# Expert scores with the gate weights held in four column groups, and another order around the last mixture's routed blocks

### What does this kernel compute?

```python
def _L0_ffn_ref(x, gate_w, w1, b1, w2, b2, shared_w1, shared_b1, shared_w2, shared_b2):
    logits = xf @ gate_w                                  # 1024 x 8
    top_logits, top_idx = jax.lax.top_k(logits, 2)
    top_gates = jax.nn.softmax(top_logits, axis=-1)
    ...
    h = gelu(jnp.einsum('nd,edh->neh', xf, w1) + b1)      # 8 experts, hidden 128
    out_e = jnp.einsum('neh,ehd->ned', h, w2) + b2
    routed = jnp.einsum('ne,ned->nd', gates, out_e)
    shared = gelu(xf @ shared_w1 + shared_b1) @ shared_w2 + shared_b2
    return (routed + shared).reshape(B, S, D)

def _L3_ffn_ref(hidden_states, router_w, w1, w2, w_gate, w_up, w_down):
    logits = x @ router_w                                 # 1024 x 8
    top_logits, top_indices = jax.lax.top_k(logits, 2)
    scores = jax.nn.softmax(top_logits, axis=-1)
    ...
    for e in range(8):                                    # rows sorted by expert
        g, u = jnp.split(permuted * mask @ w1[e], 2, axis=-1)
        out = out + jnp.where(mask, (jax.nn.silu(g) * u) @ w2[e], 0.0)
    ...
    shared = jax.nn.silu(x @ w_gate) * (x @ w_up) @ w_down
    return (combined + shared).reshape(b, s, h)
```

### What does the change do?

The gate weights, padded on the host from 8 to 32 columns, become the held operand, in one of four groups of 32 columns of the array for each quarter of the tokens; the moving operand is 256 tokens wide. The scores come out turned (expert by token) in one 128x256 tile, are copied to on-chip memory, turned by two transposes and copied again. In the last mixture block 0 is turned ahead of the last shared part of the first half; the last block's second matmuls come ahead of the second unit behind it; the last two blocks' results are stored from SyncE's queue instead of ScalarE's; merges are spread, two tiles a unit, over four shared units; and the output is stored in four pieces of two tiles.

```diff
+LANES, WIDE = 4, 32
+def score_experts(pe, core, GW, bank):
+    for c in range(NC):
+        for j in range(LANES):
+            ins = pe.matmul(core.PS[WIDE * j:WIDE * (j + 1), bank, 0:TOK // LANES], GW[:, c, :],
+                            core.XT[:, c, j * TOK // LANES:(j + 1) * TOK // LANES],
+                            start=(c == 0), stop=(c == NC - 1))
+    return ins
+def turn_scores(pe, core, LW, bank):
+    for i in range(NT // LANES):
+        ins = pe.transpose(core.PS[:, bank, TOK // LANES + i * P:TOK // LANES + (i + 1) * P],
+                           LW[:, i * P:(i + 1) * P], core.identf[:, :])
+    return ins
+def turned_scores(core, bank):
+    return core.PS[:, bank, TOK // LANES:TOK // LANES + NT // LANES * P].rearrange(
+        "p (i j e) -> p i j e", j=LANES, e=WIDE)[:, :, :, 0:8]
...
@@ moe_gelu, tensor
-            for t in range(NT):
-                for c in range(NC):
-                    ins = pe.matmul(core.PS[:, 7, t * E:(t + 1) * E], core.XT[:, c, t * P:(t + 1) * P],
-                                    GW[:, c, :], start=(c == 0), stop=(c == NC - 1))
-            ins.then_inc(logits, 1)
+            score_experts(pe, core, GW, 7).then_inc(logits, 1)
...
+                if u == 0:
+                    pe.wait_ge(lifted, 1)
+                    turn_scores(pe, core, LW, 7).then_inc(l_turned, 1)
...
@@ moe_gelu, vector
-            dve.tensor_copy(L[:, :, :], core.PS[:, 7, 0:NT * E].rearrange("p (t e) -> p t e", e=E)).then_inc(taken, 1)
+            dve.tensor_copy(LW[:, :], core.PS[:, 7, 0:TOK // LANES]).then_inc(lifted, 1)
+            dve.wait_ge(l_turned, 1)
+            dve.tensor_copy(L[:, :, :].rearrange("p (j i) e -> p i j e", j=LANES), turned_scores(core, 7)
+                            ).then_inc(taken, 1)
...
@@ route (dve_choose changes as in moe_gelu)
     def pe_logits(pe):
-        ...
+        score_experts(pe, core, GW, bank).then_inc(logits, 1)
+        pe.wait_ge(lifted, 1)
+        turn_scores(pe, core, LW, bank).then_inc(l_turned, 1)
...
@@ moe_silu, sync
+            for b in range(BLOCKS - LATE, BLOCKS):          # LATE = 2
+                sp.wait_ge(y_out, b + 1)
+                sp.dma_start(ys[b * P:(b + 1) * P, :], YB[:, b % YRING, :]).then_inc(y_stored[b % YRING], 16)
-            for t in range(NT):
-                if t < NT // 2:
-                    sp.wait_ge(merged, 2 * (t + 1))
+            for pair in range(NT // 2):
+                if pair < NT // 4:
+                    sp.wait_ge(merged, 4 * (pair + 1))
                 else:
-                    sp.wait_ge(x_added, t // 2 + 1)
-                sp.dma_start(out[t * P:(t + 1) * P, :], core.X[:, t, :]).then_inc(core.out_stored, 16)
+                    sp.wait_ge(x_added, pair + 1)
+                sp.dma_start(out[2 * pair * P:2 * (pair + 1) * P, :].rearrange("(t p) d -> p t d", p=P),
+                             core.X[:, 2 * pair:2 * pair + 2, :]).then_inc(core.out_stored, 16)
...
@@ moe_silu, tensor
             for n in range(NU + 1):
+                if n == SC + BLOCKS + 1:
+                    go_down(BLOCKS - 1)
                 if n < NU:
                     go_up(n)
...
                 if n == SC - 1:
+                    turn_x(0)
                     shared_part(n)
-                    turn_x(0)
                     turn_x(1)
...
-                if 2 <= n and units[n - 2][0] == "block":
+                if 2 <= n and units[n - 2][0] == "block" and units[n - 2][2] < BLOCKS - 1:
                     go_down(units[n - 2][2])
...
@@ moe_silu, scalar
-                if n >= 3 and units[n - 3][0] == "block":
+                if n >= 3 and units[n - 3][0] == "block" and units[n - 3][2] < BLOCKS - LATE:
...
@@ moe_silu, vector
-                if n == NU - 2:
+                if NU - 5 <= n < NU - 1:
                     dve.wait_ge(x_added, 2)
-                    for t in range(4):
-                        merge(t)
-                if n == NU - 1:
-                    for t in range(4, NT):
+                    for t in (2 * (n - NU + 5), 2 * (n - NU + 5) + 1):
                         merge(t)
...
-        "L0gate": a["L0_ffn_gate_w"], ...
+        "L0gate": wide(a["L0_ffn_gate_w"]), ...
-        "L3router": a["L3_ffn_router_w"], ...
+        "L3router": wide(a["L3_ffn_router_w"]), ...
```

More of the change, by code:

```diff
@@ L1037, in moe_gelu @@
     E, EX = 8, 10
-    logits, taken, vmax, diff, ex, gated, turned, turned_out, up, acted, down, added, biased, completed = (core.sem(n) for n in (
-        "logits", "taken", "vmax", "diff", "ex", "gated", "turned", "turned_out", "up", "acted", "down", "added",
+    logits, lifted, l_turned, taken, vmax, diff, ex, gated, turned, turned_out, up, acted, down, added, biased, completed = (core.sem(n) for n in (
+        "logits", "lifted", "l_turned", "taken", "vmax", "diff", "ex", "gated", "turned", "turned_out", "up", "acted", "down", "added",
         "biased", "completed"))
@@ L1043, in moe_gelu @@
     L = core.sb(ctx, "logit", [P, NT, E], F32)
+    LW = core.sb(ctx, "logit_rows", [P, TOK // LANES], F32)
     M8 = core.sb(ctx, "top", [P, NT, 8], F32)
@@ L1164, in route @@
     E, BLOCKS = 8, slots // P
-    logits, vmax, diff, ex, masked, counted, drawn, made, routed = (core.sem(n) for n in (
-        "logits", "vmax", "diff", "ex", "masked", "counted", "drawn", "made", "routed"))
+    logits, lifted, l_turned, vmax, diff, ex, masked, counted, drawn, made, routed = (core.sem(n) for n in (
+        "logits", "lifted", "l_turned", "vmax", "diff", "ex", "masked", "counted", "drawn", "made", "routed"))
     placed = core.sem("placed")
@@ L1229, in dve_choose @@
         dve.wait_ge(logits, 1)
-        chain(dve.tensor_copy(L[:, :, :], core.PS[:, bank, 0:NT * E].rearrange("p (t e) -> p t e", e=E)))
+        dve.tensor_copy(LW[:, :], core.PS[:, bank, 0:TOK // LANES]).then_inc(lifted, 1)
+        dve.wait_ge(l_turned, 1)
+        chain(dve.tensor_copy(L[:, :, :].rearrange("p (j i) e -> p i j e", j=LANES), turned_scores(core, bank)))
         for t in range(NT):
@@ L1297, in moe_silu @@
     SHARED_BANKS = ((6, 7), (6, 4))
-    XRING, YRING = 4, 3
+    XRING, YRING, LATE = 4, 3, 2
     XB = core.sb(ctx, "block_x", [P, XRING, D], F32)
@@ L1345, in _ @@
                 sp.dma_start(XB[:, b % XRING, :], xs[b * P:(b + 1) * P, :]).then_inc(x_in[b % XRING], 16)
-            for t in range(NT):
-                if t < NT // 2:
-                    sp.wait_ge(merged, 2 * (t + 1))
-                else:
-                    sp.wait_ge(x_added, t // 2 + 1)
-                sp.dma_start(out[t * P:(t + 1) * P, :], core.X[:, t, :]).then_inc(core.out_stored, 16)
-            sp.wait_ge(core.out_stored, 16 * NT)
+            for b in range(BLOCKS - LATE, BLOCKS):
[4 more added lines that the diff above has]
+                    sp.wait_ge(merged, 4 * (pair + 1))
+                else:
+                    sp.wait_ge(x_added, pair + 1)
+                sp.dma_start(out[2 * pair * P:2 * (pair + 1) * P, :].rearrange("(t p) d -> p t d", p=P),
+                             core.X[:, 2 * pair:2 * pair + 2, :]).then_inc(core.out_stored, 16)
+            sp.wait_ge(core.out_stored, 16 * NT // 2)
         @block.tensor
@@ L2592, in layers_kernel @@
         layer_norm(core, [])
-        router = core.sb(ctx, "L3router", [P, NC, 8], F32)
+        router = core.sb(ctx, "L3router", [P, NC, WIDE], F32)
         WD = core.sb(ctx, "L3wd", [P, 8, D], F32)
@@ L2618 @@
     by_group = np.arange(D).reshape(8, 4, 8).transpose(0, 2, 1).ravel()
+    wide = lambda w: np.pad(w, ((0, 0), (0, WIDE - w.shape[1])))
     feature = np.arange(P)
@@ L2627 @@
         "L0WfcT": a["L0_xattn_Wfc"].T, "L0bfc": a["L0_xattn_bfc"],
-        "L0gate": a["L0_ffn_gate_w"], "L0w1": a["L0_ffn_w1"], "L0b1T": a["L0_ffn_b1"].T, "L0w2": a["L0_ffn_w2"],
+        "L0gate": wide(a["L0_ffn_gate_w"]), "L0w1": a["L0_ffn_w1"], "L0b1T": a["L0_ffn_b1"].T, "L0w2": a["L0_ffn_w2"],
         "L0b2": a["L0_ffn_b2"], "L0sw1": a["L0_ffn_shared_w1"], "L0sb1T": a["L0_ffn_shared_b1"].reshape(2, P).T,
@@ L2638 @@
         "L3bvT": l3b[D:].reshape(NC, P).T, "L3bp": a["L3_xattn_bp"],
-        "L3router": a["L3_ffn_router_w"], "L3w1": a["L3_ffn_w1"], "L3w2": a["L3_ffn_w2"],
+        "L3router": wide(a["L3_ffn_router_w"]), "L3w1": a["L3_ffn_w1"], "L3w2": a["L3_ffn_w2"],
         "L3wg": a["L3_ffn_w_gate"], "L3wu": a["L3_ffn_w_up"], "L3wd": a["L3_ffn_w_down"],
```

### Where does the old version spend its time?

The page is one execution under the profiler, slowest core; times in us unless marked ns, Lnnn a source line. Parts: engine busy times, 40 slices in busy tenths (PEclk is TensorE's granted clock), DMA queues, the critical chain, the costliest instruction groups (busy, mean ns, idle before and its releaser), DMA issues. The chain is left out here.

```text
span 1071.6 us, 15390 instructions
## 1 busy us (share of the span) xinstructions
PE 925.5 (86%) x5416; PEld 537.4 (50%) x5416; DVE 618.7 (58%) x1290; ACT 527.6 (49%) x797; POOL 257.3 (24%) x304
## 2 busy tenths in 40 slices
PE   5799988997998548799889768878887999999996
PEld 3344436665587334434346623433445655666663
DVE  4688836445245874735457599999996411211213
ACT  3277773212433665568754159989985212222210
POOL 4011100000000001314532237667773050000022
PEclk9599998998999869989989875565558799999998
DMA  3513301000496004657252447789773021111012
GB/s 120 163 42 83 109 18 45 0 1 25 119 68 70 0 1 126 173 170 130 42 221 40 91 110 157 148 135 223 148 151 67 1 98 35 50 41 44 25 46 87
DMA packets 130794, 91.63 MB, mean 86 GB/s; under 512 B 92890, under 2 KB 119812, under 8 KB 129012
## 3 DMA queue, kind: packets, MB, share of 16 engines
q1 hardware_dynamic: 125822, 83.42, 34.8%
q0 software_dynamic: 1536, 4.20, 1.2%
q10 hardware_dynamic: 3360, 3.04, 0.8%
HBM read 55.50 MB, written 15.86 MB: 67 GB/s over the span
## 5 line engine op out<-in xcount | busy, mean ns | idle before, releaser
L2374 ACT ACTIVATE sb_l_E<-PS,sb_l_NB,sb_L3SQS 128x1024 uint8<-128x1024 f32 x128 | 154.4, 1207 | 18.8 <-DVE sb_l_NB L2423 9.3
L2420 DVE TENSOR_REDUCE sb_l_NM<-PS 128x1 f32<-128x1024 f32 x128 | 155.5, 1214 | 1.9 <-PE PS L2321 1.9
L2321 PE MATMUL PS<-sb_l_K,sb_l_Q 128*128 128x512 bf16 x256 | 125.5, 593 | 31.7 <-ACT sb_l_E L2374 22.0
L2265 POOL CAST sb_l_ET<-sb_l_EP 128x1024 bf16<-128x1024 uint8 x127 | 127.9, 1044 | 58.1 <-DMA sb_l_EP<-sb_l_E 58.1
L630 DVE TENSOR_REDUCE sb_negmax<-PS 128x2 f32<-128x512 f32 x128 | 84.1, 689 | 17.6 <-PE PS L470 17.4
L2331 PEld LDWEIGHTS PS<-sb_L3VI,sb_l_ET 128*128 128x128 bf16 x1024 | 54.4, 112 | 67.7 <-issue 47.1
L1385 PE MATMUL PS<-sb_L3w,sb_block_xT 128*128 x184 | 82.8, 593 | 0.7 <-issue 0.7
L618 ACT ACTIVATE sb_E<-PS 128x1024 f32<-128x1024 f32 x64 | 65.5, 1023 | 29.7 <-PE PS L533 29.6
L940 ACT ACTIVATE sb_E<-PS 128x1024 f32<-128x1024 f32 x64 | 65.3, 1024 | 26.4 <-PE PS L847 22.7
L863 POOL MEMSET sb_rms_eps<- 128x1 f32 x1 | 0.1, 98 | 275.0 <-POOLq L181 275.0
L1497 DVE TENSOR_TENSOR sb_hidden<-sb_hidden,PS 128x512 f32<-128x512 f32 x23 | 15.8, 688 | 84.6 <-ACT sb_hidden L1458 84.6
(11 more groups left out here) (356 smaller groups left out, 1773.7 us busy)
## 6 DMA issues: line engine op xcount, KB each, us to landing
sb_Q<-q SPq DMA_DIRECT2D x45, 192.0 KB
sb_L3w<-L3w SPq DMA_DIRECT2D x16, 512.0 KB, 5.8
sb_K<-k SPq DMA_DIRECT2D x24, 192.0 KB
sb_W2E<-L3w SPq DMA_DIRECT2D x8, 512.0 KB, 4.5
q<-sb_q_parts SPq DMA_DIRECT2D x12, 256.0 KB, 8.3
xs<-zero_row SPq DMA_DIRECT2D x1, 2944.0 KB, 47.3
sb_block_x<-xs SPq DMA_DIRECT2D x23, 128.0 KB, 2.2
ys<-sb_block_y ACTq DMA_DIRECT2D x23, 128.0 KB, 2.4
```

Source lines behind the costliest of these rows:

```text
L2265: return eng.tensor_copy(ET[:, u % CRING], EP[:, u // 2 % TRING, :, :, u % 2])
L2321: ins = pe.matmul(core.bank(2 * (n % SRING) + half), Q[:, h % RING, t * P:(t + 1) * P], K[:, h % RING, half * HALF:(half + 1) * HALF], sta ...
L2374: act.activation(E[:, n // 2 % ERING, :, n % 2], S(n), ACT.Exp, bias=NB[:, n:n + 1], scale=scale_of(h, t), accum_out=ZS[:, n:n + 1]).then_ ...
L2420: dve.tensor_reduce(NM[:, n:n + 1], S(n), axis=AX.X, op=ALU.max, negate=True).then_inc(maxed, 1)
```

### How long did it take before?

| | us |
|---|---|
| time, median of 3 (range) | 1071.74 (1069.12 to 1072.26) |
| span of the profiled execution | 1071.6 |
| TensorE busy in the span | 925.5 (86%) |
| VectorE busy | 618.7 (58%) |
| ScalarE busy | 527.6 (49%) |
| GpSimd busy | 257.3 (24%) |

### Faster or slower?

The kernel now needs 0.86% less time.

| | before | after |
|---|---|---|
| median, us (7 runs each, range) | 1071.22 (1068.37 to 1077.74) | 1063.7 (1058.39 to 1065.51) |
| ratio, 95% interval | | 0.9914 (0.9888 to 0.994) |
| span of the profiled execution, us | 1071.6 | 1063.1 |
| TensorE busy, us | 925.5 | 907.2 |

The kernel became faster: by 7.5 us in the medians, and by 9.2 us by the ratio (0.0086 of 1071). It is inside the range, at 3.7 us above the single time predicted.

The account below looks back on a forecast made before the run. TensorE was taken to set the pace where the change acts. Gains of 3.5 (first mixture), 3 (last mixture), 1 (block 0) and 4 us (end) sum to 11.5 us, giving 1060 us, range 1054 to 1066.

Parts of the forecast that it names:

- Scores, the price of the matmuls: Both mixtures' scores: eight 256-column matmuls replace thirty-two 8-column ones, costing some 1.8 us, up to twice at low clock.
- First mixture, 3.5 us forecast: First mixture's scores: the shorter stretch takes 3.5 us off, with the turning back's copies and transposes hidden behind the first unit.
- The share expected from the clock: First mixture's scores: part of the 3.5 us was to come from less time at a low clock.
- Last mixture, 3 us forecast: Last mixture's scores: 3 us off, with TensorE waiting about 1 us for the lift.
- Block 0, 1 us forecast: Between the first half's shared sums and block 0's matmuls, 1.9 us: ScalarE's copy hides behind a shared part, 1 us off.
- End, 4 us forecast: Kernel's end: merges spread over four units and a shorter ScalarE wait for an unknown queue take 4 us off.
- the gathers came earlier as forecast: Kernel's end: gathers about 2.5 us earlier than their 1035.49 start, against 0.5 us of new wait in TensorE.
- The strongest way to slower: Last mixture: merges waiting for gathers delay hidden products, four units lose some 4 us each, unknown-queue wait stays: 1076 us; slower 0.04.

### Why was the prediction right, and which of its steps missed?

The forecast was a gain from four terms: 3.5 us in the first mixture's scores, 3 us in the last one's, 1 us at block 0 and 4 us at the end, 11.5 us in sum, 1060 us. The kernel took 1063.7 us against 1071.22, and the ratio is 0.9914. Direction and range held. The sum did not come out of its terms as stated: two were mis-sized, and one loss was missing. That it came near is in part luck, since 2.6 us too little for the last mixture's scores and 0.6 us too little for block 0 stood against 2.2 us too much for the end and the loss of 3.3 us.

**Main cause.** TensorE sets the pace in both mixtures, and the shorter score stretches are most of the gain: the first mixture fell from 83.1 to 79.4 us, and the last mixture's scores with the first two units from 17.2 to 11.6 us. With the new scores alone the kernel took 5.7 us less (ratio 0.9947), with the new order of the last mixture alone 2.9 us less (0.9973, an interval that just reaches no change); together that is 8.6 us, against 9.2 for the whole change. What kept it from being more is a loss in a stage that nobody edited: the second layer's attention grew from 94.3 to 97.9 us.

**Scores, the price of the matmuls.** The prediction priced the eight new matmuls, of 256 columns each, at 1.8 us, or up to twice that at a low clock.
**First mixture, 3.5 us forecast: right in size, not in its path.** The scores gave 3.9 us by themselves (4.89 us from their start to the first unit's matmuls before, 1.00 after). The share expected from the clock was there and was lost again. Before, the granted clock fell to its lower level (1.2 GHz) some 2 us into the small matmuls and rose again 9 us behind their start, and a weight load of the first units took 0.34 us; after, it stayed at the upper level (2.4 GHz), and the load took 0.19 us. But TensorE then stood 1.72 us for ScalarE's first activation, which comes behind its two table loads. The clock at the start of the scores differs between executions of one program, and the gain hardly does: where the scores ran at the lower level throughout, the mixture took 85.4 us with the old ones and 81.2 us with the new ones.

**Last mixture, 3 us forecast: 5.6 us.** The term was mis-sized. Scores and turning fell from 6.8 to 2.95 us, copy and wait included, and the first two units behind them from 10.35 to 8.6 us, because the clock rose to its upper level 6 us behind the first score matmul instead of 13 (seen where weight loads fall from 0.34 to 0.19 us). Over the stretch the granted clock was 0.76 instead of 0.63. In the second profile of each kernel the stretch took 15.5 and 10.85 us, a gain of 4.7.

**Block 0, 1 us forecast: 1.6 us.** ScalarE's copy is hidden behind the last shared part, in every profile with the new order.

**End, 4 us forecast: about 1.8 us that last.** The first profiles of the two kernels differ by 5.3 us (4.9 to the last addition, 0.4 in the store), but 3.5 of it was ScalarE's wait for an unknown queue. The prediction counted on that wait, read from one execution, being shorter with the new order. In a second profile of the unedited kernel, and in one with the new scores and the old end, the wait was not there, and the old end took 48.3 us against 46.9 with the new order. Within this, the gathers came earlier as forecast: 16.1 us behind the start of the second half instead of 18.7. That alone gained nothing; the spread merges are what counts: with them put back at the end and the gathers as early, the last addition came 2.2 us later, 0.9 us later than with the old order. The strongest way to slower, merges that hold up the hidden products, did not happen: the gathers were always ahead of the merges. Its 1076 us also still held the 4 us of the end (1071.7 - 11.5 + 16), which that case would not have gained.

**The missing step.** The sum took every stage outside the change as unchanged. In all four profiles of kernels with the new scores and TensorE's shorter program (36 weight loads and matmul records for the first mixture's scores and their turning instead of 64), the second layer's attention took 97.4 to 98.3 us; in the three with the old scores it took 94.3 to 94.8. Of that, 1.35 to 2.17 us is TensorE standing at one and the same transpose. The rest comes behind it, in a group of projections: it began at the lower clock in these four (0.50 to 0.54 over its first 3.5 us) and took 8.8 to 9.3 us, against 7.1 us at the full clock in the profiles without the stand. With seven small matmuls added ahead of the scores, and the wider weights kept, the stand was gone, the attention took 94.3 us, and the kernel 1058.34 us, ratio 0.9869. So, as far as one profile of that kernel shows, the number of instructions ahead of the stage decides it. That the stand is a fetch of instructions was not shown directly, but the traces point there. A 16 KB packet of the instruction queue starts 0.16 to 0.95 us ahead of the stand, and the stand ends 2.3 to 2.5 us behind the packet's start, in all four. The four profiles without a stand have such a packet as well, about 5 us earlier in the stage (56.8 to 57.6 us behind its start instead of 61.3 to 62.1), and TensorE works on through it. The Trainium skill, "Runtime: NRT & Kernel Launch", section "Instruction fetch mechanics", says that an engine's program is refilled in 16 KiB blocks and that crossing a block is mostly hidden; the packet's size agrees, and here the crossing would be one that was not hidden. Why a fetch at another place of the same loop stops nothing stays open.

**The account.** 3.7 + 5.6 + 1.6 + 0.1 (blocks) + 1.8 = 12.8 us gained, 3.3 us given back in the attention (the change in the mean stage), so 9.5 us, against 9.2 us by the ratio. The agreement is no proof of each term, as executions of one program differ by 2 to 3 us in single stretches. Of the 3.8 us that the first profile lost ahead of the first mixture, most was of one execution: the changed kernel's second profile lost 0.8 there, and the new order alone, which changes nothing ahead of the last mixture, lost 2.0. But the five profiles with the new scores reach them at 179.4 to 182.5 us, 181.5 in the mean, and the three with the old ones at 178.6 to 180.6, 179.7 in the mean, so a lasting loss there is neither shown nor excluded.

### What carries over to other kernels?

Where a few columns are wanted from many tokens, hold the few in column groups and move the tokens: the score matmuls fell from 5.03 to 1.07 us and from 6.97 to 1.94 us, and the work behind them ran sooner at the upper clock. Count calls and records apart before pricing a matmul from a row. Before a term is taken from one profile's wait, look at that wait in a second execution: 3.5 us of this end were not the program's. And cut both profiles at the same events, the untouched stages too: here a program made shorter went with a loss of 3.3 us in a stage that nobody edited, a quarter of the gain, until seven idle matmuls took it away.

### What was not expected of the hardware?

TensorE stood 1.35 to 2.17 us without a releaser at the same instruction in four profiles out of four, each time until 2.3 to 2.5 us behind the start of a 16 KB packet of the instruction queue, and in none of the four whose programs have the old count of instructions, or nearly it. ScalarE waited some 4.4 us longer than its matmuls allowed while the gathers ran, in one execution of the kernel before and not in the other.
